# Scores and attend of a windowed-attention pipeline cut into pieces, and a new order of one pass

### What is the reference?

```python
qkv = x @ Wqkv                                   # x after shift_tokens; 16 heads of 64
q, k = l2norm(q) * qs, l2norm(k) * ksc
q = q * cos * scale + rotate_half(q) * sin * scale
k = k * cos / scale + rotate_half(k) * sin / scale
# windows of 32 tokens; each looks at itself and the window before it
sim = einsum('bhwie,bhwje->bhwij', bq, bk2) * 8.0      # masked
out = einsum('bhwij,bhwje->bhwie', softmax(sim), bv2)
x = x + out.reshape(b, n, 1024) @ Wo
xn = layernorm(x) * g + bln
a, gate = split(xn @ W1 + b1, 2)
x = x + (a * gelu(gate)) @ W2 + b2
```

### What was edited?

Scores of a group of heads are issued in two calls of four windows each, attend in four calls of two windows each; the waits are made at the first part, the signal is given at the last. The no-operation instruction ahead of attend is dropped. On PE the parts of the second group's scores stand on either side of `project(A, 1)` and two turns; the parts of attend stand two and two on either side of `turn(R, "3a")` and `hidden(C, 2)`. The parts of the first group's scores stay together. All five engines get a new order of a pass, and the banks of the moves, the order of the transposes and that of the hidden blocks follow it.

```diff
-    MOVES = "v0 v1 t0b t0a v2 t1a v3 t1b t2a t2b t3b t3a".split()
+    MOVES = "v0 v1 v2 t0a t0b t1b t1a v3 t3a t2a t2b t3b".split()
...
-        g_add, g_rn = Steps(ctx, nc, "pool_add", "add"), Steps(ctx, nc, "pool_rn", "0 1 2 3")
+        g_add, g_rn = Steps(ctx, nc, "pool_add", "add"), Steps(ctx, nc, "pool_rn", "0 1 3 2")
...
-        v_c = Steps(ctx, nc, "dve_c", "bn*2 ag*2 ve xh*2 hid0 hid2 hid1 add")
+        v_c = Steps(ctx, nc, "dve_c", "bn*2 ag*2 ve xh*2 hid0 hid1 hid2 add")
...
@@ gpsimd
+                unit_scale(R, 3)
+                rotary_add(A, 1)
                 unit_scale(R, 2)
-                rotary_add(A, 1)
-                unit_scale(R, 3)
                 last_root(F)
+                rotary_add(A, 2)
                 by_sum(B, 0)
-                rotary_add(A, 2)
                 by_sum(B, 1)
                 rotary_add(A, 3)
@@ vector
                 less_max(B, 1)
-                sums(B, 0)
                 last_stats(F)
                 cosines(A, 2)
                 hidden(C, 0)
+                squares(A, 2)
+                hidden(C, 1)
                 sines(A, 2)
-                squares(A, 2)
+                hidden(C, 2)
+                sums(B, 0)
                 sums(B, 1)
                 last_normal(F)
+                squares(A, 3)
+                cosines(A, 3)
                 probs(B, 0)
-                squares(A, 3)
-                hidden(C, 2)
-                cosines(A, 3)
                 sines(A, 3)
-                probs(B, 1)
-                hidden(C, 1)
                 attention_add(Dn)
                 ffn_add(C)
+                probs(B, 1)
@@ scalar
                 square(A, 0)
                 values(R, 0)
+                masked(B, 1)
                 values(R, 1)
+                values(R, 2)
+                square(A, 1)
+                turned(R, "0a")
                 turned(R, "0b")
-                exponent(B, 0)
-                masked(B, 1)
-                turned(R, "0a")
-                square(A, 1)
-                values(R, 2)
                 affine(C)
+                turned(R, "1b")
+                norm_log(K)
                 turned(R, "1a")
-                norm_log(K)
                 norm_root(K)
-                values(R, 3)
                 gelu(C, 0)
                 gelu(C, 1)
-                turned(R, "1b")
+                values(R, 3)
                 square(A, 2)
                 gelu(C, 2)
                 exponents_again(C)
+                exponent(B, 0)
                 exponent(B, 1)
+                turned(R, "3a")
                 heads_out(Dn, 1)
                 heads_out(Dn, 0)
                 square(A, 3)
                 masked(nxt, 0)
-                turned(R, "2b")
                 turned(R, "2a")
                 turned(R, "3b")
-                turned(R, "3a")
+                turned(R, "2b")
@@ tensor
-            def scores(n, g):
+            def scores(n, g, part):
...
-                for w in range(NW):
+                for w in range(4 * part, 4 * part + 4):
...
-                x.then_inc(p_s.sem, 1)
+                if part:
+                    x.then_inc(p_s.sem, 1)
...
-            def attend(n):
+            def attend(n, part):
...
-                at_rest(e)
-                for v in range(NW):
+                for v in range(2 * part, 2 * part + 2):
...
-                x.then_inc(p_pv.sem, 1)
-                bank[1] = (a_ov, "1", n)
+                if part == 3:
+                    x.then_inc(p_pv.sem, 1)
...
-                scores(B, 0)
+                scores(B, 0, 0)
+                scores(B, 0, 1)
                 project(A, 0)
+                back(C)
                 values(R, 0)
                 values(R, 1)
+                values(R, 2)
+                scores(B, 1, 0)
+                project(A, 1)
+                turn(R, "0a")
                 turn(R, "0b")
-                turn(R, "0a")
-                back(C)
-                project(A, 1)
-                values(R, 2)
+                scores(B, 1, 1)
+                normed(C)
+                turn(R, "1b")
                 turn(R, "1a")
-                normed(C)
-                scores(B, 1)
-                values(R, 3)
                 hidden(C, 0)
                 last(F)
-                turn(R, "1b")
+                values(R, 3)
                 project(A, 2)
+                hidden(C, 1)
+                attend(Dn, 0)
+                attend(Dn, 1)
+                turn(R, "3a")
+                hidden(C, 2)
+                attend(Dn, 2)
+                attend(Dn, 3)
+                project(A, 3)
                 turn(R, "2a")
-                hidden(C, 1)
-                attend(Dn)
-                hidden(C, 2)
-                project(A, 3)
                 turn(R, "2b")
                 combine(Dn)
                 turn(R, "3b")
-                turn(R, "3a")
                 contract(C)
```

More of the change, by code:

```diff
@@ L1214, in transformer_phase @@
         g_nt = Steps(ctx, nc, "pool_nt", "yy hyy hyyc y")
-        g_add, g_rn = Steps(ctx, nc, "pool_add", "add"), Steps(ctx, nc, "pool_rn", "0 1 2 3")
-        p_tr, a_tr = Steps(ctx, nc, "pe_tr", "0b 0a 1a 1b 2a 2b 3b 3a"), Steps(ctx, nc, "act_tr", "0b 0a 1a 1b 2b 2a 3b 3a")
+        g_add, g_rn = Steps(ctx, nc, "pool_add", "add"), Steps(ctx, nc, "pool_rn", "0 1 3 2")
+        p_tr, a_tr = Steps(ctx, nc, "pe_tr", "0a 0b 1b 1a 3a 2a 2b 3b"), Steps(ctx, nc, "act_tr", "0a 0b 1b 1a 3a 2a 3b 2b")
         p_v, a_v = Steps(ctx, nc, "pe_v", "0 1 2 3"), Steps(ctx, nc, "act_v", "0 1 2 3")
@@ L1303, in unit_scale @@
                 b, c = n + u // 2, (u + 2) % 4 * HEADS
-                if u in (0, 2):
+                if u in (0, 3):
                     e.wait_ge(g_nt.sem, g_nt.at("y", b))
@@ L1480, in hidden @@
                     e.wait_ge(a_c.sem, a_c.at("ge2", n))
-                elif j == 2:
+                elif j == 1:
                     e.wait_ge(p_c.sem, p_c.at("h3", n))
@@ L1699, in scores @@
                 q, k = qT[n % 2], kT[n % 2]
-                if g == 0:
-                    e.wait_ge(a_tr.sem, a_tr.passed(n + 1))
-                e.wait_ge(a_mask.sem, a_mask.at("mk", 2 * n + g))
-                for w in range(NW):
+                if part == 0:
+                    if g == 0:
+                        e.wait_ge(a_tr.sem, a_tr.passed(n + 1))
+                    e.wait_ge(a_mask.sem, a_mask.at("mk", 2 * n + g))
+                for w in range(4 * part, 4 * part + 4):
                     for j in range(4):
@@ L1727, in project @@
                     take(n + 1)
-            def attend(n):
+            def attend(n, part):
                 if n is None:
                     return
[L1732 to L1738, removed]
-                at_rest(e)
-                for v in range(NW):
+                if part == 0:
+                    if n:
+                        e.wait_ge(v_wo.sem, v_wo.at("xa", n - 1))
+                    e.wait_ge(a_v.sem, a_v.passed(n + 1))
+                    e.wait_ge(v_tt.sem, v_tt.at("tt", 2 * n + 1))
+                    if n + 1 < NP:
+                        e.wait_ge(v_s.sem, v_s.at("su", 2 * n + 3))
+                    free(1)
+                    bank[1] = (a_ov, "1", n)
+                for v in range(2 * part, 2 * part + 2):
                     wd = KEYS if v < NW - 1 else WIN
@@ L1827, in contract @@
                     e.wait_ge(w2_l, 16 * (n // NSEQ + 1))
-                e.wait_ge(v_c.sem, v_c.at("hid1", n))
+                e.wait_ge(v_c.sem, v_c.at("hid2", n))
                 for j in range(HC):
```

### What did one profiled run look like?

How to read it: one execution, slowest core, us unless ns; L and a number is a source line. 1 busy time by engine, 2 the same in 40 slices (tenths; PEclk the granted TensorE clock), 3 DMA queues, 4 the chain that set the end, 5 groups by cost and what they waited for, 6 DMA issues and landing times.

```text
span 4520.3 us, 149223 instructions
## 1 busy us (share of the span) xinstructions
PE 3896.4 (86%) x67429; PEld 2666.5 (59%) x67429; DVE 3136.0 (69%) x5129; ACT 2228.0 (49%) x3263; POOL 2356.6 (52%) x1644
## 2 busy tenths in 40 slices
PE   6999999768888888888888888888888888888886
PEld 4776777635555555555555555555555555555555
DVE  4445444557777777777777777777777777788884
ACT  3111111435555556665556665555556565555553
POOL 2101010156656666666666666666666666666662
PEclk8999999989999999999999999999999999999997
DMA  3101010000000000000000000000000000000000
GB/s 146 57 38 57 38 57 38 1 6 8 9 10 11 23 21 10 9 10 23 22 9 9 10 23 20 10 9 9 22 23 10 10 10 19 19 16 13 13 12 13
DMA packets 50654, 98.35 MB, mean 22 GB/s; under 512 B 11611, under 2 KB 40678, under 8 KB 45542
## 3 DMA queue, kind: packets, MB, share of 16 engines
q1 hardware_dynamic: 49286, 88.42, 6.2%
q10 hardware_dynamic: 736, 0.40, 0.0%
HBM read 61.25 MB, written 2.36 MB: 14 GB/s over the span
## 4 chain that ended last, share of the span: by engine, by line
PE 40%; DVE 16%; issue 10%; ACT 7%; POOL 5%; DMA 1%; SPq 0%; DVEq 0%; POOLq 0%; ACTq 0%
PE pQ L1723 11%; PE pW L1745 7%; PE pC L1820 6%; ACT sq L1584 4%; PE pW L1706 4%; DVE n L1451 4%; PE pC L1830 3%; PE pM L1785 3%; DVE m L1439 3%; DVE rot L1429 3%; POOL rot L1308 3%; DVE PT L1419 2%; PE pW L1785 2%; PE pW L1771 2%; DVE hh L1484 2%
## 5 line engine op out<-in xcount | busy, mean ns | idle before, releaser
L1316 POOL TENSOR_TENSOR rot<-rot,m 128x1024 f32<-128x1024 f32 x384 | 907.1, 2362 | 598.7 <-DVE m L1439 598.2
L1584 ACT ACTIVATE sq<-pQ 128x1024 f32<-128x1024 f32 x380 | 389.4, 1025 | 847.6 <-PE pQ L1723 814.1
L1308 POOL TENSOR_TENSOR rot<-rot,rn 128x1024 f32<-128x1024 f32 x384 | 729.0, 1910 | 7.5
L1451 DVE TENSOR_REDUCE n<-sq 128x16 f32<-128x1024 f32 x380 | 461.5, 1214 | 373.4 <-ACT sq L1584 373.4
L1745 PE MATMUL pW<-PT,V 32*64 32x64 f32 x24576 | 322.8, 235 | 213.9 <-issue 213.9
L1429 DVE TENSOR_TENSOR rot<-pQ,tabl 128x1024 f32<-128x1024 f32 x380 | 459.6, 1209 | 57.0 <-ACT sq L1584 55.9
L1439 DVE TENSOR_TENSOR m<-pQ,tabl 128x1024 f32<-128x1024 f32 x380 | 461.6, 1215 | 5.3 <-POOL rot L1316 5.2
L1745 PEld LDWEIGHTS pW<-PT,V 32*64 32x64 f32 x24576 | 294.1, 135 | 262.9 <-issue 262.9
L1723 PE MATMUL pQ<-wk,xs 128*128 128x512 f32 x760 | 422.1, 684 | 5.8 <-DVE m L1439 4.8
L597 POOL TENSOR_TENSOR b_xcT<-b_cB,b_xT 128x2048 f32<-128x2048 f32 x16 | 72.2, 4515 | 604.3 <-DMA b_cB<-b_crow 604.3
L1723 PE MATMUL pQ<-wq,xs 128*128 128x512 f32 x760 | 377.7, 620 | 6.2 <-DMA xs<-XT 3.3
(11 more groups left out here) (238 smaller groups left out, 7038.1 us busy)
## 6 DMA issues: line engine op xcount, KB each, us to landing
b_cB<-b_crow SPq DMA_DIRECT2D x32, 1024.0 KB, 5.9
xs<-XT SPq DMA_DIRECT2D x192, 64.0 KB, 2.4
ys<-XT SPq DMA_DIRECT2D x192, 64.0 KB
wq<-in_wqkv SPq DMA_DIRECT2D x6, 512.0 KB, 3.6
wk<-in_wqkv SPq DMA_DIRECT2D x6, 512.0 KB, 4.9
wv<-in_wqkv SPq DMA_DIRECT2D x6, 512.0 KB, 4.8
wo<-in_wo SPq DMA_DIRECT2D x6, 512.0 KB, 5.4
w<-in_w SPq DMA_DIRECT2D x6, 384.0 KB, 3.8
```

Source lines behind the costliest of these rows:

```text
L1308: e.tensor_tensor(r, r, rn[b % 2][:, c:c + HEADS].unsqueeze(2).to_broadcast([P, HEADS, HD]), ALU.mult)\
L1316: e.tensor_tensor(rot[j % RING][:, :], rot[j % RING][:, :], m2[:, :, :].rearrange("p h d -> p (h d)"), ALU.add)\
L1451: e.tensor_reduce(n2[:, c:c + HEADS], heads(squared(j)), AX.X, ALU.add).then_inc(v_red.sem, 1)
L1584: e.activation(squared(j), projected(j), ACT.Square).then_inc(a_sq.sem, 1)
```

### How long did it take before?

| | before |
|---|---|
| median of 3 | 4525.05 us |
| profiled execution, its own time | 4522.37 us |
| its span | 4520.3 us |
| granted clock of TensorE, mean | 0.953 |
| PE busy | 3896.4 us (86%), 67429 matmuls |
| DVE busy | 3136.0 us (69%) |
| ACT busy | 2228.0 us (49%) |
| POOL busy | 2356.6 us (52%) |
| chain that ended last | PE 40%, DVE 16%, issue 10%, ACT 7%, POOL 5% |

### Did it help?

Change in run time: -11.0%.

| | before | after |
|---|---|---|
| median of 4 (same call) | 4523.74 us | 4027.34 us |
| range | 4521.66 to 4527.89 us | 4024.96 to 4035.88 us |
| ratio, with its 95% interval | | 0.8905 (0.889 to 0.892) |
| span of the profiled execution | 4520.3 us | 4026.2 us |
| granted clock of TensorE, mean | 0.953 | 0.98 |

The account below looks back on a forecast made before the run. PE was taken to bound the kernel; idle time and slow matmuls gave near 2.9 us a pass, 2 us kept, over 96 units 192 us: 4525 - 192 = 4333 us. Predicted 4330 us, 4210 to 4470 in 8 cases of 10.

Parts of the forecast that it names:

- PE sets the pace: Where the change acts, PE bounds the kernel: busy 86% of the span against 69% for DVE, 35.85 us a pass.
- the pause in attend goes away when its long burst of tiny matmuls is broken up: Attend's 256 records in a row lose 2.2 us a pass to issue; bursts of 128 may pause as seldom as scores.
- 1.5 to 1.9 us of idle time a pass: In attend on PE: idle time gained a pass if its halves pause as seldom as the scores do.
- about 1 us of slow matmuls: Hidden matmuls behind attend's pause take 2.08 us instead of 1.03; about 1 us a pass gained without the pause.
- A discount from 2.9 to 2 us a pass: Over the whole pass: PE and DVE close the loop nearly together, so only 2 us of 2.9 is kept.
- The new order, which puts the second transpose of the probabilities behind DVE's last addition: That transpose comes 1.2 us ahead of the next pass's maxima, so not all of the gain reaches the end.
- The way to the other side, DVE closing the loop at 4621 us: Transpose and waits for squares and additions cost 3 us of DVE a pass, giving 4621 us; chance of slower 0.11.

### Why the prediction missed: the pause was right, a second wait was left out

**The main cause of the outcome.** PE had two separate stretches of idle time in nearly every pass, and the change removed nearly all of both. The first is the pause in the middle of attend, where PE waits for its next block of 256 instructions: 213.9 us in the whole execution, now 23.4 us. The splits of scores and attend alone, put into the old order, took 229 us off (ratio 0.9488): 152 us of idle time in attend and 74 us of PE's busy time, as matmuls behind such a pause often run at half clock. The second is the wait of the contraction with W2 for DVE's last hidden block, 166.1 us, now 1.0 us; moving that one DVE instruction ahead of the cosines in the old order took 195 us off (ratio 0.9567). Both edits together gave a ratio of 0.902, 439 us, and the whole change 0.8905, 496 us.

**PE sets the pace, and the pause in attend goes away when its long burst of tiny matmuls is broken up: right, with a reason that was left open.** The burst is where PE uses up 256 instructions fastest, in 1.5 us; a burst of 128 is not safe as such, for with only the turn of 0.5 us between the halves attend still idled for 103.2 us. With the splits alone, in the old order, the terms came out as forecast: I had said 1.5 to 1.9 us of idle time a pass and about 1 us of slow matmuls; measured were 152 us / 96 = 1.6 us of idle time and 74 us / 96 = 0.8 us of busy time.

**A discount from 2.9 to 2 us a pass, for DVE nearly closing the loop: too careful, but the smaller part of the miss.** The splits alone gave 229 us / 96 = 2.4 us a pass.

**The new order, which puts the second transpose of the probabilities behind DVE's last addition, was counted as a cost only, and here the prediction failed.** The sum had one term, the pause with its slow matmuls, and a discount for the new order; the wait for DVE's last hidden block stood in it at nothing, so it came to 192 us where 496 were measured. The new order was a gain of its own. It takes the last hidden block out from behind DVE's cosines, sines and a transpose, so that the contraction starts without a wait. The wait stood in the trace of before, 1.77 us in a pass, and had a term of its own to give: 166 us of idle time by the trace, 195 us by the run with this edit alone. Put late again in the new kernel, that same DVE instruction cost 159 us (4186.78 against 4027.34 us), and this wait was 159.8 us again. With both waits and PE's lower busy time as the profiles have them, 190 + 165 + 143 us, the sum is 498 us; the spans of the two profiles differ by 494, as the smaller waits that came and went nearly cancel.

**The way to the other side, DVE closing the loop at 4621 us: did not come.** DVE's busy share rose from 69% to 77%, yet PE waits only 23.5 us for the sines before a projection. It was not far off, though: in two runs of the new order with the last hidden matmuls put behind all of attend, DVE does come late and PE waits 172 and 187 us for it.

### What carries over to other kernels?

Before a reordering is priced, list every wait of the bounding engine with its total over the run, and ask of each whether the new order touches it; an instruction of another engine that only moves can be worth as much as the headline edit. When idle time on issue moves through the program by a constant number of instructions from pass to pass, it belongs to the supply of instructions and not to the instruction that it precedes; then put longer instructions among the short ones, so that more time passes per block. What is put between should be work that another engine is waiting for.

### What did the runs show of the hardware?

PE's instructions come in packets of 256. Attend uses up 256 in 1.5 us, and its 127 pauses of 0.8 us or more in the kernel before all end 1.2 to 1.6 us after a packet has landed, 2.4 to 8.9 us after the step before. This was read from the place of the pauses and from the size and time of the packets; no run changed the number of instructions, and only the dependence on spacing was tested.

The slow matmuls behind a pause are the clock. The windows of the kernel before, around a pause of 2.46 us; the columns are the stretch, its us, busy time of PE, PEld, DVE, ACT and POOL, the granted clock, the DMA share and GB/s:

```profile
2422.13:2423.68 1.55, 1.55 (x128) 1.44 (x128) 1.55 (x3) 0.68 (x1) 1.55 (x2) 1.00 0.06 11
2423.68:2426.15 2.47, 0.01 (x2) 0.00 (x1) 1.08 (x2) 0.00 (x0) 2.47 (x2) 0.97 0.00 0
2426.15:2428.45 2.30, 2.30 (x22) 1.90 (x22) 1.25 (x1) 1.73 (x2) 2.30 (x2) 0.50 0.00 0
```

Behind the pause the granted clock is 0.50, which is 1.2 of 2.4 GHz. Around a contract wait of 1.77 us it stays at full:

```profile
1542.00:1543.10 1.10, 0.00 (x0) 0.00 (x0) 1.10 (x3) 0.02 (x1) 1.10 (x1) 1.00 0.02 7
1543.10:1544.60 1.50, 1.50 (x7) 1.06 (x7) 0.28 (x1) 0.00 (x0) 1.50 (x2) 1.00 0.03 7
```

In the transformer layers of the kernel before, the trace has 70 stretches at half clock. 63 of them belong to pauses in attend of 1.4 to 2.5 us, and only 2 to the 93 contract waits. The runs say the same: with the contract wait alone removed the mean clock stays at 0.95, and with the splits alone it rises from 0.953 to 0.976. So a pause in attend often costs its own length and then some: 152 us of idle time brought 74 us of busy time with it. But the cause of a wait does not decide this. With only the turn between the halves, 42 of the 98 waits of 0.8 us or more for the sines, each of these 42 of 1.71 us, were followed by half clock; one such projection:

```profile
1581.50:1584.50 3.00, 3.00 (x4) 0.94 (x4) 2.78 (x5) 0.00 (x0) 3.00 (x2) 0.50 0.02 5
```

With all of attend in one piece in the new order, it was 1 of 100 such waits.

The Trainium skill, page "TensorE: Matmul & The Clock Gate", section "What's actually happening", has these two levels and says that an idle engine is put back to 1.2 GHz; that the clock falls after some idle stretches and not after others of like length is what the windows above show, and no run here tells what decides it.
